# Dots copied by ScalarE, a maximum kept in parts, and early steps placed two units forward

**Profile.** The page is one execution under the profiler, slowest core; times in us unless marked ns, Lnnn a source line. Parts: engine busy times, 40 slices in busy tenths (PEclk is TensorE's granted clock), DMA queues, the critical chain, the costliest instruction groups (busy, mean ns, idle before and its releaser), DMA issues.

```text
span 2160.9 us, 37573 instructions
## 1 busy us (share of the span) xinstructions
PE 2093.5 (97%) x10632; PEld 1734.9 (80%) x10632; DVE 1782.5 (82%) x5276; ACT 1249.4 (58%) x2084; POOL 1074.4 (50%) x865
## 2 busy tenths in 40 slices
PE   7888799999999999999999999999999999999998
PEld 6877799987777777777777777777777777777778
DVE  7999899998777778777778777777877777787787
ACT  1000111115777777777777777777777777777776
POOL 0000033334666666666666666666666666666664
PEclk9999999999999999999999999999999999999999
DMA  9999999997342333234233323423332342333320
GB/s 409 430 430 431 427 414 429 428 430 283 129 162 97 121 138 129 97 127 164 97 121 136 131 97 127 165 97 121 137 130 97 124 167 97 121 132 136 108 87 12
DMA packets 76703, 416.67 MB, mean 193 GB/s; under 512 B 4088, under 2 KB 4216, under 8 KB 55304
## 3 DMA queue, kind: packets, MB, share of 16 engines
q1 hardware_dynamic: 76680, 416.40, 49.7%
HBM read 415.04 MB, written 1.34 MB: 193 GB/s over the span
## 4 chain that ended last, share of the span: by engine, by line
PE 84%; DMA 9%; DVE 5%; issue 1%; ACT 1%; POOL 0%; SPq 0%; DVEq 0%
DMA pair_buf<-in_pair 9%; PE xg_ps L450 5%; PE xg_ps L452 4%; PE xg_ps L451 4%; PE u_ps L450 4%; PE r_ps L451 4%; PE u_ps L452 4%; PE r_ps L452 4%; PE r_ps L450 4%; PE u_ps L451 4%; PE r_ps L456 4%; PE u_ps L456 4%; PE hg_ps L460 4%; PE hg_ps L456 4%; PE r_ps L460 4%; PE u_ps L460 4%
## 5 line engine op out<-in xcount | busy, mean ns | idle before, releaser
L319 POOL TENSOR_TENSOR x_lo<-pair_buf,x_hi 128x512 fp32r<-128x512 f32 (+1 forms) x394 | 501.0, 1271 | 626.4 <-ACT x_hi L663 626.4
L347 POOL TENSOR_TENSOR ua<-u,att_bc 128x512 f32<-128x512 f32 (+1 forms) x399 | 506.8, 1270 | 31.8 <-ACT u L654 31.8
L645 ACT ACTIVATE xg_ps<-xg_ps,w_nat 128x512 f32<-128x512 f32 (+1 forms) x399 | 259.9, 651 | 366.8 <-PE xg_ps L452 366.7
L819 DVE SCALAR_TENSOR_TENSOR keep<-ua,h_ps 128x512 f32<-128x512 f32 (+1 forms) x398 | 268.3, 674 | 235.9 <-POOL ua L347 233.9
L840 DVE TENSOR_TENSOR h_lo<-h_ps,h_hi 128x512 fp32r<-128x512 f32 (+1 forms) x397 | 269.8, 679 | 80.5 <-ACT h_hi L659 59.6
L654 ACT ACTIVATE u<-u_ps,gate_bias 128x512 f32<-128x512 f32 (+1 forms) x410 | 278.3, 679 | 88.9 <-PE u_ps L460 88.9
L649 ACT ACTIVATE r<-r_ps,gate_bias 128x512 f32<-128x512 f32 (+1 forms) x410 | 278.1, 678 | 79.3 <-PE r_ps L460 60.1
L835 DVE SCALAR_TENSOR_TENSOR xg_ps<-hg_ps,w_nat,r 128x512 f32<-128x512 f32 (+1 forms) x399 | 293.9, 736 | 1.4 <-PE xg_ps L478 0.8
L829 DVE TENSOR_TENSOR h_ps<-xg_ps,keep 128x512 f32<-128x512 f32 (+1 forms) x396 | 272.2, 687 | 13.5
L824 DVE TENSOR_TENSOR xg_ps<-ua,xg_ps 128x512 f32<-128x512 f32 (+1 forms) x399 | 269.8, 676 | 4.1 <-ACT xg_ps L645 4.1
L415 PE MATMUL h_ps<-w_att,pair_buf 128*128 128x129 f32 x1600 | 226.0, 285 | 35.8 <-DMA pair_buf<-in_pair 35.4
(11 more groups left out here) (111 smaller groups left out, 4186.6 us busy)
## 6 DMA issues: line engine op xcount, KB each, us to landing
pair_buf<-in_pair SPq DMA_DIRECT2D x70, 2560.0 KB, 17.6
pair_buf<-in_pair SPq DMA_DIRECT2D x78, 1280.0 KB, 8.7
att_bc<-att_dram SPq DMA_DIRECT2D x77, 1280.0 KB, 7.0
pair_buf<-in_pair SPq DMA_DIRECT2D x10, 1536.0 KB, 13.3
pair_buf<-in_pair SPq DMA_DIRECT2D x10, 1024.0 KB, 15.2
att_bc<-att_dram SPq DMA_DIRECT2D x1, 768.0 KB, 5.5
w_nat<-in_w_all SPq DMA_DIRECT2D x1, 515.5 KB, 26.6
att_dram<-attT_lo SPq DMA_DIRECT2D x2, 256.0 KB
```

Of the source, the lines that this page charges most:

```text
L319: nc.gpsimd.tensor_tensor(x_lo[s][:, cols], x[:, cols], x_hi[s][:, cols].bitcast(F32), ALU.subtract)\
L347: nc.gpsimd.tensor_tensor(ua_sb[q][:, cols], u_sb[q][:, cols], att_bc[g][:, c, t % TC, cols], ALU.mult)\
```

**Timings so far.**

| what | value |
|---|---|
| median of 3 runs | 2162.08 us (2161.76 to 2163.53) |
| profiled execution, its own time | 2162.75 us |
| its span in the trace | 2160.9 us |
| TensorE matmul busy (PE) | 2093.5 us, 97% |
| VectorE busy (DVE) | 1782.5 us, 82% |
| ScalarE busy (ACT) | 1249.4 us, 58% |
| GpSimd busy (POOL) | 1074.4 us, 50% |

**Reference program.**

```python
aw = jnp.einsum('bti,hi->bth', targets, W_w) + W_b
att = jax.nn.softmax(jnp.sum(aw * history_states, -1, keepdims=True), axis=1)
xu = jnp.einsum('bth,oh->bto', history_states, xu_w) + xu_b   # xr, xg alike
...
def step(h, xs):
    xu_t, xr_t, xg_t, a_t = xs
    u = jax.nn.sigmoid(xu_t + h @ hu_w.T + hu_b) * a_t
    r = jax.nn.sigmoid(xr_t + h @ hr_w.T + hr_b)
    g = jnp.tanh(xg_t + r * (h @ hg_w.T + hg_b))
    h = (1.0 - u) * h + u * g
    return (h, None)
...
out = jnp.concatenate([h, targets[:, 0]], axis=-1) @ ln2_w.T + ln2_b
```

**Change tried.** ScalarE now copies the dots into `scores` and makes the selector that picks an attention row (`select`). VectorE takes the maximum of each half turn of group 2 into `part_max`, and at the end the maximum of these twenty parts; group 1's maximum is taken as before. GpSimd makes the update gate times the candidate for group 2's first state, so that VectorE has one product left there. In the loop, GpSimd updates the early state before it makes the low part of the next input. In a turn, the early steps' matmuls from the state part on stand two units further forward, and VectorE's product too.

```diff
             with nc.Fori(1, A_ITERS, engines=(ENGINE.Pool,), hint_back_edge=True) as i:
+                pre_state(i - 1)
                 split_low(i + 1, x_pre, x_kept[:, bass.ds(i, 1), :].rearrange("p a n -> p (a n)"))
-                pre_state(i - 1)
                 pre_low(i - 1)
                 pre_weigh(i, i + 1)
             pre_state(LEAD - 1)
             pre_low(LEAD - 1)
+            nc.gpsimd.tensor_tensor(ua_sb[1][:, :], u_sb[1][:, :], g_open[:, :], ALU.mult).then_inc(ua_open, 1)
...
+                    if j == 6:
+                        reset_of_state(0, FULL, i)
                     if j == 8:
-                        reset_of_state(0, FULL, i)
-                    if j == 10:
                         state_hi(u_ps[0], HU, 0, FULL, False)
                         state_lo(u_ps[0], HU, 0, FULL).then_inc(u_mm, 1)
-                    if j == 12:
+                    if j == 10:
                         att_row(i, i + 1)
-                    if j == 13:
+                    if j == 11:
                         pe.wait_ge(rg_done, i + 1)
...
-                    if j == 16:
+                    if j == 14:
                         candidate_of_history(i + 1, 0, x_pre, FULL)
...
+            def keep_dots(i, at, p):
+                act.wait_ge(a_dots, i * (2 * BODY) + (2 * (at + HALF) + V_BANKS))
+                nc.scalar.activation(scores[:, :, bass.ds(i * BODY + at, HALF)], s_dots[p][:, :, :], ACT.Copy)\
+                    .then_inc(a_sum, 1)
+
+            def select(t):
+                nc.scalar.activation(sel[:, :], ident[:, t].to_broadcast([P, P]), ACT.Copy).then_inc(sel_ready, 1)
...
                 split_pre(i, x_kept[:, bass.ds(i, 1), :].rearrange("p a n -> p (a n)"))
                 pre_round(i - 1)
+                act.wait_ge(row_mm, i)
+                select(bass.ds(i, 1))
+                keep_dots(i, T - HALF, 1)
                 reset_gate(i + 1, 0, FULL)
                 update_gate(i + 1, 0, 0, FULL)
+                keep_dots(i, T, 0)
                 evict_row(i)
                 candidate(i + 1, 0, g_pre, FULL)
             nc.scalar.preload_act_table(ACT.Exp)
             pre_round(LEAD - 1)
+            keep_dots(0, UNITS - HALF, 1)
+            act.wait_ge(a_sum, 4 * A_ITERS)
             softmax_exp(1)
...
-            def keep_dots(i, at, p):
-                dve.wait_ge(a_dots, i * (2 * BODY) + (2 * (at + HALF) + V_BANKS))
-                nc.vector.tensor_copy(scores[:, :, bass.ds(i * BODY + at, HALF)], s_dots[p][:, :, :]).then_inc(a_sum, 1)
+            def max_of_dots(i, at, p):
+                dve.wait_ge(a_dots, i * (2 * BODY) + (2 * (T + at + HALF) + V_BANKS))
+                nc.vector.reduce_max(part_max[:, :, bass.ds(i * 2 + at // HALF, 1)].rearrange("p k a -> p (k a)"),
+                                     s_dots[p][:, :, :], AX.X).then_inc(sm_part, 1)
...
-                    if j == 3:
-                        dve.wait_ge(row_mm, i)
-                        select(bass.ds(i, 1))
-                    if j == 14:
+                    if j == 1:
+                        max_of_dots(i, -HALF, 1)
+                    if j == HALF:
+                        dve.wait_ge(sm_part, i * 2)
+                    if j == HALF + 1:
+                        max_of_dots(i, 0, 0)
+                    if j == 0:
+                        dve.wait_ge(sm_part, i * 2 - 1)
+                    if j == 12:
                         dve.wait_ge(g_done, i + 1)
...
-            keep_dots(0, UNITS - HALF, 1)
-            softmax_max(1)
+            dve.wait_ge(a_dots, 2 * UNITS + V_BANKS)
+            nc.vector.reduce_max(part_max[:, :, 2 * A_ITERS - 1], s_dots[1][:, :, :], AX.X).then_inc(sm_part, 1)
+            dve.wait_ge(sm_part, 2 * A_ITERS)
+            nc.vector.reduce_max(neg_max[:, 1, :], part_max[:, :, :], AX.X, negate=True).then_inc(sm_max, 1)
             softmax_inverse(1)
...
-            nc.vector.tensor_tensor(ua_sb[1][:, :], u_sb[1][:, :], first_ps[:, :], ALU.mult).then_inc(ua_open, 1)
             dve.wait_ge(ua_open, 1)
-            dve.wait_ge(g_done, 2)
-            nc.vector.tensor_tensor(h_ps[1][:, :], ua_sb[1][:, :], g_open[:, :], ALU.mult).then_inc(h_done, 1)
+            nc.vector.tensor_tensor(h_ps[1][:, :], ua_sb[1][:, :], first_ps[:, :], ALU.mult).then_inc(h_done, 1)
```

**Outcome.** The edit hardly moved the run time (+0.33%).

The changed kernel takes 2169.71 us (median of 7 runs, 2166.9 to 2171.43), the kernel before 2162.23 us beside it; the ratio is 1.0033, with a 95% interval of 1.0024 to 1.0043. The profiled execution took 2170.13 us, its span is 2168.3 us against 2160.9 us before: 7.4 us to explain.

The account below looks back on a forecast made before the run. Loads were taken to bound the score stage and TensorE the main loop. Terms -1.9 - 0.6 + 0.3 gave about -2.2 us, so 2159.9 us, range 2157.8 to 2162.0.

Parts of the forecast that it names:

- GpSimd's new order: First looped turn: three state operations ahead of the input's low part delay TensorE, mostly made good later; charged 0.3 us.
- the hold: First looped turn: three GpSimd operations of 1.28 us ahead of the low part hold TensorE's third unit by about 3 us.
- The softmax tail: After the last score: small maxima replace the last dots copy and the 800-element maximum; about 1.9 us saved.
- The guess that the 1.22 us copy had waited: Last copy of dots: it spanned the rounding on GpSimd beside it, so it was thought to have waited; took 1.22 us.
- eight turns at 0.89 us, or somewhat more, make most of it good: Group 2's score loop: compute gains about 0.89 us a turn on the loads, recovering most of the roughly 3 us delay.
- its strongest way to the other side: Delay empties the transfer queue or is not made good before the last turn: over 3 us beyond the gain, 2165 us.
- The early steps ahead and VectorE's lighter last turn: Last turn of group 2: VectorE loses selector and copies, gains two small maxima; may give another 0.3 to 1 us.
- The main loop "only starts earlier or later": Long main loop after the scores: keeps its instructions, bound by TensorE, so only its start time moves.
- The single product for group 2's first state: Group 2's first state: not on the path, since ScalarE's tanh ends when the product would be wanted.

**Why the prediction was wrong.**

The prediction was 2159.9 us, 2.2 us less; the measured time is 2169.71 us, 7.5 us more. The main cause is GpSimd's new order in the early steps: with that order alone undone, the changed kernel took 2165.2 us, 2.0 us over the kernel before in place of 7.5. Most of what is left goes with a pause in VectorE's code at the very end: with the hold gone, the main loop started 1.15 us ahead of the kernel before, and its last half steps took 2.40 us longer. The shares do not simply add up: the two reorderings alone, put on the kernel before, cost 2.1 us (2164.80 against 2162.66 us).

1. **The softmax tail, -1.9 us: right.** From the last score to the first exponential it took 2.31 us before and 0.60 us after, 1.71 us less. The guess that the 1.22 us copy had waited beside GpSimd's operation fits a run in which GpSimd had finished by then: the same copy took 0.18 us. The Trainium skill, "GPSIMD Engine Reference", Specifications, says that GpSimd shares its SBUF interfaces with VectorE for some of VectorE's instructions; these two durations agree with it.

2. **GpSimd's new order, charged 0.3 us: the step that failed.** GpSimd now does three state operations ahead of the low part of the next input, and the prediction held that "eight turns at 0.89 us, or somewhat more, make most of it good". The hold itself was foreseen: TensorE waited 3.05 us in the first looped turn. It cost more than the wait. The product came 3.95 us later than before, TensorE's granted clock then fell to 0.50 of full speed (1.2 GHz), and by the next turn the same product stood at 319.29 us, 4.67 us behind the run with the old order (314.62 us). None of it was made good: the last unit ended at 510.65 us, and at 505.95 us with the old order back, 4.70 us earlier. The catching-up was counted wrongly in two ways.
   - The turns in hand. Transfers come 24.48 us apart and turns took 23.59 us before. The kernel before needed about eight of the ten turns to work off the lag that it already had, so that only two turns' gain was in hand. The changed turns take 23.98 us, which gains 0.50 us a turn where 0.89 was counted; no load bounds any later turn, so a delay, once taken, stays to the end.
   - The loads. The prediction set the hold against transfers that go on regardless. But VectorE stood idle with TensorE, 4.06 us, and freed no buffer; the next transfer was issued at 300.26 us in place of 296.39, and the DMA engines moved 248 and 170 GB/s from 298 to 302 us, against 446 and 362 before. With the early steps at their old places, where turns take 23.56 us and loads do bound the end, the last data came 2.86 us later than before and the last unit ended 2.86 us later. The prediction had named this, a hold that empties the transfer queue, as its strongest way to the other side, with a chance of 0.05.

3. **The early steps ahead and VectorE's lighter last turn, taken for a gain of 0.3 to 1 us: no gain, and a cost in every turn.** From the first early matmul of the last looped turn to the end of the last unit it took 23.46 us before and 23.47 us in the changed kernel. TensorE sets the pace between the first and the last early matmul of a turn, and VectorE over the other units, and only a few banks lie between the two. Two units forward moves two units from the first stretch (0.92 us each) to the second (1.11 us each), and every turn is 0.38 us longer, though VectorE has less to do. With the old places back, a turn took 23.56 us, the last unit ended 2.5 us earlier and the kernel took 2168.76 us.

4. **The main loop "only starts earlier or later": wrong.** In the last half steps VectorE pauses 2.24 us with no wait behind it, and the end came 3.40 us later than the loop's own shift explains. About 1 us of that is the fall of TensorE's clock behind the pause, an estimate from three kernels with the same pause and no such fall, whose last stretch took 53.83 to 54.02 us in place of 54.93. The pause stands at the same instruction, 2.2 to 2.5 us long, in four kernels with the changed VectorE program, and not in the kernel before with the two reorderings alone (2164.80 us). The kernel before has one pause of this kind as well, 1.90 us, at the start of group 2; there it lies ahead of turns that catch up, in the changed kernel it lies where nothing can be made good. Eight memsets of 0.26 us in all, put where VectorE waits anyway, made the kernel before 10.9 us slower, with pauses of 4.6 and 2.3 us in recurrence steps that had none: a few idle instructions ahead of VectorE's code change where it pauses. That the pauses are code loading was argued, not shown. The Trainium skill, "Runtime: NRT & Kernel Launch", Instruction fetch mechanics, says that engines fetch code in blocks and that crossing a block is mostly hidden; no run here shows the fetch itself, and these pauses were not hidden.

The single product for group 2's first state was rightly held to be off the path. What the lighter VectorE work is worth in the whole time stays open: with both reorderings undone the main loop started 1.93 us ahead of the kernel before, 1.7 us of it from the softmax tail, yet the kernel took 2166.75 us with the pause in it, and no version without the pause was found.

**What to carry to other kernels.**

When a stage is bound by loads, count how many turns it has in hand before compute falls behind for good, check that the same change does not lengthen the turn that must catch up, and ask whether a hold also keeps buffers from coming free, since then the loads are late too. Two engines that feed each other through a few banks share a turn in stretches with one pacing each, so spread the inserted work over the units instead of packing it (fourteen units did better than twelve here), even if each engine's sum stays the same. After an edit to a long program look through every engine for pauses that end on nothing, also in code that was not touched, and try an idle instruction or two before giving the time to the edit.

**What the runs showed of the hardware.**

- Eight one-column memsets at VectorE's start, 0.26 us of work in a wait of about 10 us for the first data, cost 10.9 us on the kernel before (2173.55 against 2162.66 us) and put the changed kernel 12.8 us over the kernel before in place of 7.5. The longest of the pauses that they brought, 4.55 and 4.28 us, fell in early rounds of the main loop, the others in code that runs once.
- Of four kernels whose TensorE stood still for some 2.5 us behind the same VectorE pause (2.45 to 2.75 us), only the changed one, with the shortest of these waits, shows the clock fall: 0.50 of full speed (1.2 GHz) from 2120 to 2122 us. Its last stretch took 54.93 us, against 53.83 to 54.02 us in the other three. In kernels with idle memsets it fell to 0.50 behind a wait of 2.50 us and behind one of 1.90 us, and not behind one of 1.73 us. Why it fell in some alone was not tried.
